# Wave attention in a four-stage transformer kernel: low parts of x moved between engines, sine tables from one angle a phase, products ordered by part

**Profiler page.** How to read it: one execution, slowest core, us unless ns; L and a number is a source line. 1 busy time by engine, 2 the same in 40 slices (tenths; PEclk the granted TensorE clock), 3 DMA queues, 4 the chain that set the end, 5 groups by cost and what they waited for, 6 DMA issues and landing times.

```text
span 1136.1 us, 19209 instructions
## 1 busy us (share of the span) xinstructions
PE 1029.5 (91%) x5944; PEld 898.8 (79%) x5945; DVE 792.9 (70%) x1338; ACT 461.3 (41%) x782; POOL 467.0 (41%) x455
## 2 busy tenths in 40 slices
PE   4879974669999999999999999998999999999994
PEld 3657753559999999899997788787888888888883
DVE  7978989699999998678878634333444444446886
ACT  5835434324444444556773122222222223233336
POOL 3211113224554444622210288886650400008886
PEclk9989987679999999999999999999999999999997
DMA  7100020000000000031133155756333111213435
GB/s 291 38 19 19 0 84 0 33 1 1 1 0 0 0 0 2 1 117 50 44 127 115 49 193 174 237 166 208 106 106 110 49 53 51 69 49 112 125 107 185
DMA packets 41349, 87.80 MB, mean 77 GB/s; under 512 B 5971, under 2 KB 27733, under 8 KB 39893
## 3 DMA queue, kind: packets, MB, share of 16 engines
q0 software_dynamic: 9696, 35.66, 10.2%
q1 hardware_dynamic: 20804, 39.20, 9.6%
q10 hardware_dynamic: 10800, 12.32, 3.5%
HBM read 57.80 MB, written 29.36 MB: 77 GB/s over the span
## 4 chain that ended last, share of the span: by engine, by line
PE 55%; DVE 14%; DVEq 9%; POOL 8%; issue 8%; ACT 3%; DMA 1%; POOLq 1%; another core or an unknown queue 0%; ACTq 0%
PE PS L1736 15%; PE PS L1738 14%; PE PS L1737 14%; POOL gathered L994 6%; PE PS L2108 3%; PE PS L1860 3%; DVEq L1320 2%; DVEq L1216 2%; POOL pause L998 1%; DVEq L1332 1%; DVE hx L1228 1%; PE PS L2092 1%; PE PS L1765 1%; DVEq L1229 1%; DVE qinv L1219 1%
## 5 line engine op out<-in xcount | busy, mean ns | idle before, releaser
L1673 DVE TENSOR_TENSOR hb<-PS,gs 128x512 f32<-128x512 f32 x71 | 49.1, 692 | 150.2 <-ACT gs L725 145.1
L994 POOL DMA_INDIRECT gathered<-expert_outputs,pos x64 | 66.5, 1040 | 139.3 <-DMA expert_outputs<-ye 127.1
L1736 PE MATMUL PS<-EWs,xeh 128*128 x284 | 118.8, 418 | 0.0
L1738 PE MATMUL PS<-EWs,xel 128*128 x284 | 111.5, 392 | 0.0
L1737 PE MATMUL PS<-EWs,xeh 128*128 x284 | 110.9, 391 | 0.0
L725 ACT ACTIVATE gs<-PS 128x512 f32<-128x512 f32 x71 | 42.6, 600 | 158.4 <-PE PS L1738 143.9
L1736 PE MATMUL PS<-WGh,bxh 128*128 128x352 f32 x256 | 88.5, 346 | 14.1 <-DVE hv L1314 12.1
L1860 PE MATMUL PS<-WD,htf 128*128 128x256 f32 x384 | 88.5, 380 | 1.6 <-ACT htf L522 1.5
L1677 DVE TENSOR_TENSOR hel<-PS,heh 128x512 fp32r<-128x512 f32 x71 | 49.1, 692 | 55.2 <-ACT heh L730 48.0
L1736 PE MATMUL PS<-EWs,heh 128*128 x284 | 85.7, 302 | 2.1 <-issue 1.1
L1737 PE MATMUL PS<-WGl,bxh 128*128 128x352 f32 x256 | 85.8, 335 | 0.0
(11 more groups left out here) (364 smaller groups left out, 3081.0 us busy)
## 6 DMA issues: line engine op xcount, KB each, us to landing
raw_of<-experts POOLq DMA_DIRECT2D x6, 1536.0 KB
expert_outputs<-ye SPq DMA_DIRECT2D x71, 128.0 KB
xe<-tokens_by_expert ACTq DMA_DIRECT2D x65, 128.0 KB
xraw<-xT SPq DMA_DIRECT2D x8, 512.0 KB, 5.0
X<-x SPq DMA_DIRECT2D x1, 4096.0 KB, 16.9
tokens<-X SPq DMA_DIRECT2D x8, 512.0 KB, 3.2
y<-X SPq DMA_DIRECT2D x7, 512.0 KB
raw_of<-experts SPq DMA_DIRECT2D x2, 1536.0 KB, 9.7
```

The source lines that it names most:

```text
L994: pool.indirect_dma_start(out=gathered[c][:, j, t], out_offset=None, in_=YS, in_offset=bass.IndirectOffsetOnAxis(ap=pos[:, j, 4 * c + t:4 ...
L1673: dve.tensor_tensor(hb[:, h], PS[:, 3], gs[:, h], ALU.mult).then_inc(e_hb, 1)
L1736: pe.matmul(out_, wh, vh, start=first, stop=False)
L1738: return pe.matmul(out_, wl, vh, start=False, stop=last_)
```

**Old kernel.**

| what | us |
| --- | --- |
| time, median of 3 runs (lowest, highest) | 1128.72 (1127.77, 1130.33) |
| span of the profiled execution | 1136.1 |
| PE, VectorE busy in the whole span | 1029.5, 792.9 |
| wave stage, to the last `wave` on VectorE (its last row ends) | 173.3 |
| GpSimd, one x low part, 128x1024 (shortest, median, longest) | 2.36, 2.80, 3.34 |
| VectorE, a product 128x1024 of float32 in SBUF (L1159) | 1.23 |
| VectorE, two `qf` operations (L1087), the pair at 98.19 us | 1.29 |
| VectorE, `dsum` (L1155) at 83.41 us and at 120.51 us | 1.42, 0.16 |

**Computes.**

```python
qkvg = x @ Wqkvg.T + bqkvg
q, k, v, gate_raw = jnp.split(qkvg, 4, axis=-1)
q_feat, k_feat = elu(q) + 1.0, elu(k) + 1.0
deposit = k_feat * v                                   # added into a field of 512 places
kernels = exp(-alpha * t) * cos(omega * t + phi)       # one per head, alpha = softplus(damping)
kernels = kernels / clip(sum(abs(kernels)), 1e-8)
convolved = irfft(rfft(field) * rfft(kernels))         # causal convolution
field_c = softmax(field_coupling) @ convolved
output = q_feat * gathered(field_c) * sigmoid(gate_raw)
x = layernorm(x + output @ Wout.T + bout)
```

**Patch.** VectorE takes five of the eight low parts of x (c = 0 to 4), GpSimd keeps c = 5, 6 and 7, each behind a wait for a point of VectorE's program: the scans of batch 1, the `wave` of batch 1, the scans of batch 2. The weights' low parts come first on VectorE, one by one among the first small operations. The angle chain keeps one angle for each phase instead of two: its sine is the sine table, and the cosine table is the sine of a quarter turn less the absolute angle. ScalarE so runs 12 activations for the tables instead of 8. In `project` the products go by part: high x high for both k, then low weights, then low x, and the wait for the low x moves to the last part of the first output block. Semaphores of the third stage are merged (`c_whi2` into `c_whi`, `c_wlo2` into `c_wlo`) without a change of its order.

```diff
@@ scalar
-            for i, (table, turns) in enumerate(TABLES):
+            for i, (cos_, sin_, turns, phase) in enumerate(TABLES):
                 act.wait_ge(turns_done, i + 1)
                 for m in range(KD):
-                    act.activation(table[:, m], turns[:, m], ACT.Sin, bias=sm[:, PHASE[i], m:m + 1], scale=-TWO_PI).then_inc(act_s, 1)
+                    act.activation(cos_[:, m], turns[:, m], ACT.Abs, bias=sm[:, phase, m:m + 1], scale=-TWO_PI)
+                for m in range(KD):
+                    act.activation(sin_[:, m], turns[:, m], ACT.Sin, bias=sm[:, phase, m:m + 1], scale=-TWO_PI).then_inc(act_s, 1)
+                act.drain()
+                for m in range(KD):
+                    act.activation(cos_[:, m], cos_[:, m], ACT.Sin, bias=sm[:, 14, m:m + 1], scale=-1.0).then_inc(act_s, 1)
@@ gpsimd
-            split_low(0, 0)
-            split_low(0, 1)
...
-            split_low(1, 0)
             for m in range(KD):
                 pool.wait_ge(act_s, 14 + m)
                 pool.tensor_tensor(Wv[:, 0, m, 0:CH], Wv[:, 0, m, 0:CH], cosB[:, m], ALU.mult).then_inc(kernel_set, 1)
-            split_low(1, 1)
-            with pool.Fori(1, B - 1) as b:
-                for h in range(2):
-                    split_low(b + 1, h)
-                inverse_deviation(b - 1)
+            def split_low(c):
+                pool.wait_ge(x_hi, c + 1)
+                pool.tensor_tensor(xl[:, c % 2], xraw[:, c % 2], xh[:, c % 2].bitcast(F32), ALU.subtract).then_inc(x_lo, 1)
+
+            pool.wait_ge(scanned, 2)
+            split_low(5)
+            pool.wait_ge(wave0, KD * 2)
+            split_low(6)
+            inverse_deviation(0)
+            pool.wait_ge(scanned, 3)
+            split_low(7)
+            inverse_deviation(1)
             inverse_deviation(B - 2)
@@ vector
+            def split_low(b, h):
+                dve.wait_ge(x_hi, 2 * b + h + 1)
+                dve.tensor_tensor(xl[:, h], xraw[:, h], xh[:, h].bitcast(F32), ALU.subtract).then_inc(x_lo, 1)
+            def weight_low(k):
+                dve.wait_ge(wq_hi, k + 1)
+                dve.tensor_tensor(WQl[:, k], wraw[:, k], WQh[:, k].bitcast(F32), ALU.subtract).then_inc(wq_lo, 1)
+            weight_low(0)
...
+            weight_low(1)
...
+            split_low(0, 0)
...
-            for k in range(KD):
-                dve.wait_ge(wq_hi, k + 1)
-                dve.tensor_tensor(WQl[:, k], wraw[:, k], WQh[:, k].bitcast(F32), ALU.subtract).then_inc(wq_lo, 1)
...
             for m in range(KD):
                 dve.tensor_scalar(F1[:, m], iota, sm[:, 4, m:m + 1], None, ALU.mult)
-                dve.tensor_scalar(F2[:, m], iota, sm[:, 5, m:m + 1], None, ALU.mult)
             dve.drain()
             dve.tensor_scalar(S1[:], F1[:], ROUND, ROUND, ALU.add, ALU.subtract)
-            dve.tensor_scalar(S2[:], F2[:], ROUND, ROUND, ALU.add, ALU.subtract)
...
             dve.tensor_tensor(F1[:], F1[:], S1[:], ALU.subtract)
-            dve.tensor_tensor(F2[:], F2[:], S2[:], ALU.subtract)
-            dve.drain()
-            dve.tensor_tensor(Wv[:, 0, :, 0:CH], F1[:], F2[:], ALU.add)
-            dve.drain()
-            for i, (table, turns) in enumerate(TABLES):
-                for m in range(KD):
-                    dve.tensor_scalar(turns[:, m], Wv[:, 0, m, 0:CH], sm[:, 14 + i, m:m + 1], ROUND, ALU.add, ALU.add)
-                dve.drain()
+            dve.wait_ge(act_s, 2)
+            dve.reciprocal(cs[:, 2], cs[:, 1]).then_inc(dve_s, 1)
+            dve.drain()
+            for m in range(KD):
+                dve.scalar_tensor_tensor(Wv[:, 0, m, 0:CH], iota, sm[:, 5, m:m + 1], F1[:, m], ALU.mult, ALU.add)
+            dve.drain()
+            dve.tensor_scalar(F2[:], Wv[:, 0, :, 0:CH], ROUND, None, ALU.add)
+            for m in range(KD):
+                dve.tensor_scalar(S2[:, m], Wv[:, 0, m, 0:CH], sm[:, 17, m:m + 1], ROUND, ALU.add, ALU.add)
+            dve.drain()
+            for turns in (F2, S2):
                 dve.scalar_tensor_tensor(turns[:, 0:KD], turns[:, 0:KD], ROUND, Wv[:, 0, :, 0:CH], ALU.subtract, ALU.subtract).then_inc(turns_done, 1)
+            split_low(0, 1)
...
             half(0, 0, 0)
+            split_low(1, 0)
...
                 for S, F in ((S1, F1), (S2, F2)):
                     for m in range(KD):
-                        dve.tensor_tensor_scan(S[:, m], sm[:, 18, m:m + 1].to_broadcast([P, CH]), F[:, m], 0.0, ALU.mult, ALU.add)
+                        last_ = dve.tensor_tensor_scan(S[:, m], sm[:, 18, m:m + 1].to_broadcast([P, CH]), F[:, m], 0.0, ALU.mult, ALU.add)
+                last_.then_inc(scanned, 1)
...
                 half(b, par, 0)
+                if b == 1:
+                    split_low(b + 1, 0)
                 wave(b - 1, before)
...
             conv(0)
+            split_low(1, 1)
@@ tensor
-                pe.wait_ge(x_lo, c + 1)
+                pe.wait_ge(x_hi, c + 1)
...
                     for k in range(KD):
-                        mm = three(PS[:, j], WQh[:, k, o * P:(o + 1) * P], WQl[:, k, o * P:(o + 1) * P],
-                                   xh[:, h, k], xl[:, h, k], k == 0, k == KD - 1)
+                        pe.matmul(PS[:, j], WQh[:, k, cols], xh[:, h, k], start=k == 0, stop=False)
+                    for k in range(KD):
+                        if j == ORDER[0][0] and c == 0:
+                            pe.wait_ge(wq_lo, k + 1)
+                        pe.matmul(PS[:, j], WQl[:, k, cols], xh[:, h, k], start=False, stop=False)
+                    if j == ORDER[h][0]:
+                        pe.wait_ge(x_lo, c + 1)
+                    for k in range(KD):
+                        mm = pe.matmul(PS[:, j], WQh[:, k, cols], xl[:, h, k], start=False, stop=k == KD - 1)
                     mm.then_inc(proj, 1)
...
-            pe.wait_ge(wq_lo, KD)
+            pe.wait_ge(wq_hi, KD)
             project(0, 0)
```

More of the change, by code:

```diff
@@ L206, in build @@
         assert place["at"] <= kept + EARLY_AT
-        (c_ld, c_whi, c_wlo, c_wp, c_whi2, c_wlo2, c_xt, c_xhi, c_xlo, c_y, c_yhi, c_ylo, c_z, c_zhi, c_zlo, c_sim, c_max,
+        (c_ld, c_whi, c_wlo, c_wp, c_xt, c_xhi, c_xlo, c_y, c_yhi, c_ylo, c_z, c_zhi, c_zlo, c_sim, c_max,
          c_exp, c_pt, c_phi, c_plo, c_pv, c_res, c_bias, c_mv, c_rs, c_ln) = (sem("c_" + n) for n in (
-            "ld", "whi", "wlo", "wp", "whi2", "wlo2", "xt", "xhi", "xlo", "y", "yhi", "ylo", "z", "zhi", "zlo", "sim", "max",
+            "ld", "whi", "wlo", "wp", "xt", "xhi", "xlo", "y", "yhi", "ylo", "z", "zhi", "zlo", "sim", "max",
             "exp", "pt", "phi", "plo", "pv", "res", "bias", "mv", "rs", "ln"))
@@ L300, in build @@
                              "oproj", "ob_rows", "ln_sum", "ln_done"))
+        scanned = sem("scanned")
         mv_done, rs_done, act_g, act_k = sem("mv_done"), sem("rs_done"), sem("act_g"), sem("act_k")
@@ L314, in down_parts @@
             return 2 * AHEAD + 5 * (c - AHEAD) + (j + 1 if j < 3 else 5)
-        PHASE = (11, 20, 21, 23)
-        TABLES = tuple(zip((cosA, sinA, cosB, sinB), (F1, F2, S1, S2)))
+        TABLES = ((cosA, sinA, F2, 15), (cosB, sinB, S2, 16))
         block = ctx.enter_context(nc.Block())
@@ L569, in fold_high @@
                     act.wait_ge(c_wp, j + 1)
-                    act.activation(QKh[:, j].rearrange("p k c -> p (k c)"), PS[:, 2 + j], ACT.Copy, scale=(SCALE, 1.0)[j]).then_inc(c_whi2, 1)
+                    act.activation(QKh[:, j].rearrange("p k c -> p (k c)"), PS[:, 2 + j], ACT.Copy, scale=(SCALE, 1.0)[j]).then_inc(c_whi, 1)
             def x_high(c, h):
@@ L773, in _ @@
             pool.memset(zrow[:], 0.0)
-            def split_low(b, h):
-                pool.wait_ge(x_hi, 2 * b + h + 1)
-                pool.tensor_tensor(xl[:, h], xraw[:, h], xh[:, h].bitcast(F32), ALU.subtract).then_inc(x_lo, 1)
-            split_low(0, 0)
-            split_low(0, 1)
             pool.wait_ge(ld_c, 16)
@@ L1028, in _ @@
         def _(dve):
-            dve.wait_ge(ld_cp, 16)
-            dve.tensor_reduce(cs[:, 0], cpl[:], AX.X, ALU.max, negate=True).then_inc(dve_s, 1)
+            def split_low(b, h):
[5 more added lines that the diff above has]
+            weight_low(0)
             dve.wait_ge(ld_wc, 32)
@@ L1035, in _ @@
             dve.tensor_scalar(nbc[:], bc[:, 6:8], 0.5, None, ALU.mult)
-            dve.memset(sm[:, 14], 0.25)
-            dve.memset(sm[:, 15], 0.0)
+            weight_low(1)
             dve.drain()
@@ L1040, in _ @@
             dve.tensor_scalar(sm[:, 13], sm[:, 7], ROUND, ROUND, ALU.add, ALU.subtract)
+            split_low(0, 0)
+            dve.wait_ge(ld_cp, 16)
+            dve.tensor_reduce(cs[:, 0], cpl[:], AX.X, ALU.max, negate=True).then_inc(dve_s, 1)
+            dve.memset(sm[:, 14], TWO_PI / 4)
+            dve.memset(sm[:, 15], 0.0)
             dve.drain()
@@ L1043, in _ @@
             dve.tensor_tensor(sm[:, 17], sm[:, 7], sm[:, 13], ALU.subtract)
-            dve.drain()
```

(34 more changed lines are left out.)

**Estimate beforehand.** The prediction took a chain through VectorE to bound the wave stage. Savings of 2.75 (start), 4.2, 1.26 and 4.4 us made 12.6, net about 12 after small costs: 1117 us, 8 times in 10 between 1112 and 1122.

**After the run.** Run time went down by 0.89%.

The changed kernel takes 1118.11 us (1117.94 to 1119.44) where the kernel before, run again beside it, takes 1129.24 us. The ratio is 0.9911, 95% interval 0.9897 to 0.9925: faster by 11.1 us, 0.9%. The span of the profiled execution fell by more, from 1136.1 to 1117.6 us; most of the surplus is in the profiled execution of before, where TensorE has six gaps that no engine explains, 6.5 us together (1.0 us in the changed kernel), in the expert stage between 640 and 1022 us. So what follows goes by the wave stage: its last `wave` on VectorE hands over to the quantised weights at 162.04 instead of 173.20 us, 11.16 us earlier, which agrees with the timed difference.

A forecast was written before the change was run, and what follows sets the result against it.

The forecast's parts named there:

- a chain through VectorE: Wave stage: VectorE nearly always busy from 36.35 to about 173 us, its end releasing what follows, which should shift whole.
- Start and first convolution: Start of the wave stage and first convolution: features gain 2.75 us, and GpSimd's stretch of VectorE goes, 4.2 us.
- The 1.26 us of batch 1: VectorE in batch 1: 1.26 us saved as GpSimd's stretch of an operation goes.
- The 4.4 us of batch 2: VectorE, two 3.5 us groups that take 1.29 us undisturbed: 2.2 us saved on each, 4.4 together.
- VectorE's stretches: VectorE operations on SBUF lengthened beside GpSimd's subtractions; first convolution 2.29 to 0.16 and 2.24 to 0.16 us.
- The low parts on VectorE: Low parts added to VectorE in the wave stage: 1.23 us each, falling mostly into its waits.
- The three left on GpSimd: Low parts kept on GpSimd: run beside undisturbed additions reading PSUM, may hold the next product 0.3 us twice.
- the prediction's way to the other side: Wave stage: low parts cost VectorE 6.2 us, statistics and features 2.5 each, start lost; about 1131 us; slower 0.03.
- The start: Start of the wave stage: TensorE begins at about 8.8 us, tables end at about 33.6, features gain only 2.75 us.

**Why the prediction was right, and where its sum was off.**

**The main cause.** The kernel became 11.1 us faster (1129.24 to 1118.11 us) because GpSimd no longer subtracts x low parts while VectorE runs operations that collide with it. Both directions show it. With the low parts alone moved, and the angles, tables and product order left as before, the kernel took 1119.21 us against 1128.12. With everything else of the change in place and the low parts back on GpSimd it took 1127.47 us, ratio 0.9992 (0.9982 to 1.0002). That the low parts merely came sooner for TensorE does not explain it: up to 173 us in the kernel before, no idle time of TensorE ends with a low part from GpSimd.

**What bounds the stage.** The prediction took a chain through VectorE as the bound of the whole wave stage and added up what each of its operations would save. That holds up to the first coupling, at the residual additions inside the convolution of batch 2, and in the last convolution. Between them TensorE worked without a gap (69.73 to 128.42 us before, 61.79 to 148 us changed), and what VectorE saved there was not time saved. The same rows of both kernels (start, us) show where the gain arose:

| row | before | changed | earlier by |
| --- | --- | --- | --- |
| TensorE, first coupling products (batch 0) | 64.44 | 57.16 | 7.28 |
| TensorE, first projection product behind them | 69.73 | 61.79 | 7.94 |
| TensorE, coupling products of batch 1 | 100.22 | 92.27 | 7.95 |
| TensorE, coupling products of batch 2 | 136.07 | 125.75 | 10.32 |
| TensorE, last coupling products (batch 3) | 166.45 | 156.12 | 10.33 |
| VectorE, first weights after the last `wave` | 173.20 | 162.04 | 11.16 |

Start and first convolution were forecast at 6.95 us and gave 7.28. The 1.26 us of batch 1 gave nothing (7.94 to 7.95). The 4.4 us of batch 2 gave 2.4. The remaining 1.5 us (0.66 and 0.83) were in no forecast: the first and the last coupling products took 5.20 and 5.21 us instead of 5.85 and 6.04, at a mean granted clock of 0.70 both times instead of 0.62 and 0.60, a mix of TensorE's two levels (1.2 and 2.4 GHz). So two terms were 3.3 us too high together, and a better clock made up for almost half of it. That the forecast of about 12 us came so near is in part luck.

**VectorE's stretches.** The prediction took 2.1 us for each of two small operations of the first convolution and 1.26 us for one of batch 1. The lengths were right to a tenth: an addition of two columns that had taken 2.29 us took 0.16, a two-column scaling 0.14 instead of 2.24, the column sum of batch 1 0.16 instead of 1.42. From the table load of the second half's features to the sum Y of batch 0 the shift (by how much a row comes earlier than in the kernel before) grew from 3.08 to 7.29 us, by 4.2. In batch 1 the shift on VectorE grew to 8.60 us, but VectorE then waited for columns from TensorE, and was back at 7.95 us by the second features of batch 2. That the moment counts, not the number of subtractions, was shown by letting GpSimd's three remaining ones run as soon as their inputs were there: 1121.69 us, with two groups on VectorE at 3.32 and 3.47 us again. The Trainium skill says the like under "SBUF — State Buffer", section "Who interferes with whom": a VectorE instruction with two inputs in SBUF contends with a GpSimd instruction that reads SBUF, over a shared pair of ports that works as an exclusive lock. The traces agree: with the low parts back on GpSimd the subtraction ended at 48.09 us and the stretched addition at 48.11.

**The two groups of batch 2** were priced at 2.2 us each, 4.4 together. On VectorE the gain was 3.6 us (the shift went from 7.95 us at the start of the group to 11.57 at the next convolution): once undisturbed, the second query feature (`qf`) waited 0.67 us for ScalarE, which waited for TensorE's next column. The stage kept 2.4 us of it, since TensorE had only its wait of 2.09 us for the residual additions to give back: in batch 3 VectorE, now ahead, waited 0.17 and 0.67 us for key and gate columns where it had waited for nothing, and the shift fell from 11.57 to 10.33 us by the next features. This term was mis-sized by 2.0 us.

**The low parts on VectorE** were said to cost 1.23 us each and to fall mostly into waits. They took 1.22 to 1.23 us, half of the 2.42 us of GpSimd. Two of them, behind the first convolution and ahead of the first `wave`, did delay that `wave` (it came 5.0 us earlier while Y of batch 0 came 7.3 us earlier), but VectorE's waits for ScalarE in the next half fell from 6.7 to 4.5 us and took up the 2.2 us. The Trainium skill, "GPSIMD Engine Reference", section "Key points", calls VectorE about twice as fast in elementwise work, which these two durations bear out.

**The three left on GpSimd** were said to run beside additions that read PSUM without harm, with at most 0.3 us twice on the next product; the prediction's way to the other side had the statistics stretched by 2.5 us. The four additions took 2.46 us and the eight statistics 2.71 us, as in the kernel before without GpSimd, and the next product followed at once: they cost nothing.

**The start** was right in size and wrong in its cause. The prediction let products by part and the shorter angle chain bring 2.75 us, and counted that as a gain of its own. The features did begin 3.08 us earlier, and in the changed kernel this lasted through the first convolution. But the moved low parts alone brought 1.49 us of it: VectorE's angle chain of the kernel before had a stretch of its own (two operations in 3.03 us that take 0.88 undisturbed), which the prediction put at nothing. And with the low parts left on GpSimd the start was worth 0.65 us in the time (1127.47 against 1128.12), which is within the noise. Of 2.31 us at the features, 1.63 were left behind the first coupling products, which took 6.53 instead of 5.85 us, and 0.5 at the end of the stage: TensorE waited 2.11 us for VectorE's additions all the same and then ran at a lower granted clock (0.76 instead of 1.00 from 129 to 136 us). The terms do not add up independently. What the start adds to the moved low parts is 1.9 us at the end of the wave stage in the traces (163.94 against 162.04 us) and 1.1 us in the times (1119.21 against 1118.11), whose ranges overlap; it was not settled more finely, and angles, tables and product order were not tried apart.

**What to carry to other kernels.**

Where VectorE sets the pace, look for small operations on it that take microseconds in the trace, and see what GpSimd runs at that moment: an addition of 128x2 elements that takes 2.29 us, and 0.16 elsewhere, is a wait. Before adding up what they would save, look at the engine that VectorE feeds: where TensorE works without a gap, as here between the first coupling and the last convolution but for one wait, a shorter VectorE saves no more than the idle time that TensorE has left (2.09 us here). Moving a GpSimd subtraction to VectorE can pay even if VectorE is the busier engine, because it costs 1.23 us there and had cost VectorE up to 2.2 us from outside; what stays on GpSimd should be tied by a semaphore to a stretch in which VectorE adds from PSUM or takes statistics (2.46 and 2.71 us here, with and without GpSimd). A microsecond won ahead of a stage whose engines wait for each other is not worth a microsecond at the end: test such a gain with the other parts of the change undone.

**What the runs showed that was not expected.**

A better start was eaten by TensorE's clock. With all low parts on GpSimd and the start kept, TensorE reached the wait for the residual additions 1.6 us earlier, found the same wait (2.11 us, 2.09 in the kernel before), and then needed 7.13 us for 24 products, where the kernel before needed 5.56. From 129 to 136 us its mean granted clock was 0.76 against 1.00, a mix of its two levels (1.2 and 2.4 GHz) against the upper one alone. Why it fell after the one wait and not after the other, the runs do not show.

The coupling products behind the longer idle times of TensorE varied as well. The first ones took 5.20 us in the changed kernel and 5.42 with the low parts alone moved, after 4.95 and 5.39 us of idle time; 5.85 us in the kernel before, after 9.61; and 6.53 us with the low parts back on GpSimd, after 9.16. The last ones took 5.21 us in the changed kernel and 6.04 in the kernel before, both after 7.67 us. So the idle time alone does not order them, and each is one execution; differences of this size, up to 1.3 us, sit in every shift that is read behind them.
